# Filler matmuls of TensorE noted only for long planned gaps, no longer for short ones

### What is the reference?

```python
x = x + tanh(g_xattn[0]) * attention0(layernorm(x), ctx, mask)   # 16 heads of 8, 77 keys
x = x + tanh(g_ffn[0])   * relu_ffn(layernorm(x))                # 128 -> 512 -> 128
x = x + tanh(g_xattn[1]) * attention1(layernorm(x), ctx)
x = x + tanh(g_ffn[1])   * moe_top2(layernorm(x))                # 16 experts, a shared one
x = x + tanh(g_xattn[2]) * attention2(layernorm(x), ctx)
x = x + tanh(g_ffn[2])   * moe_argmax(layernorm(x))              # 32 experts
x = x + tanh(g_xattn[3]) * slots_gru(layernorm(x), ctx)          # 3 iterations, one after the other
x = x + tanh(g_ffn[3])   * int8_matmul(layernorm(x))
```

### What does the change do?

A second constant, `FILL_GAP`, replaces `FILLER` as the least planned idle time for which fillers are noted. How many fillers a gap gets is computed as before. Nothing else differs.

```diff
 FILLER = 0.22
+FILL_GAP = 1.0
 FILL_FROM = 20.0
...
             if at > FILL_FROM:
                 (bank, earlier), since = banks.first_free(drained)
                 idle = at - max(free["pe"], since) - FILLER
-                if idle >= FILLER:
+                if idle >= FILL_GAP:
                     fillers[st.key] = bank, earlier, int(idle / FILLER)
```

### What did one profiled run look like?

The page is one execution under the profiler, slowest core; times in us unless marked ns, Lnnn a source line. Parts: engine busy times, 40 slices in busy tenths (PEclk is TensorE's granted clock), DMA queues, the critical chain, the costliest instruction groups (busy, mean ns, idle before and its releaser), DMA issues.

```text
span 345.3 us, 5466 instructions
## 1 busy us (share of the span) xinstructions
PE 313.7 (91%) x2014; PEld 191.7 (56%) x2014; DVE 221.6 (64%) x622; ACT 139.2 (40%) x291; POOL 68.1 (20%) x113
## 2 busy tenths in 40 slices
PE   6899899996699999999999988999999978988982
PEld 2463556482334364556897424468579755756431
DVE  4888842659814278464987827236354888788965
ACT  2245163212455653355102473531143564566340
POOL 7135030324001002000005101002031423131430
PEclk9999999999989999999999999999999997899999
DMA  7960000003000000000000000000000000000002
GB/s 189 329 262 0 2 2 0 3 1 132 0 2 2 0 2 0 0 1 2 0 2 0 3 0 3 0 2 0 0 2 2 0 1 2 0 0 3 0 0 62
DMA packets 6960, 8.71 MB, mean 25 GB/s; under 512 B 3068, under 2 KB 5782, under 8 KB 6678
## 3 DMA queue, kind: packets, MB, share of 16 engines
q1 hardware_dynamic: 6933, 8.37, 7.2%
HBM read 7.84 MB, written 0.52 MB: 24 GB/s over the span
## 4 chain that ended last, share of the span: by engine, by line
PE 63%; DVE 21%; ACT 8%; POOL 4%; issue 3%; DVEq 0%; POOLq 0%; ACTq 0%
PE psum L854 56%; DVE mx L1551 7%; ACT wide L1238 4%; POOL nw L794 2%; PE psum L943 2%; ACT wide L1356 1%; DVE wide L1721 1%; DVE xn L1427 1%; PE psum L981 1%; ACT xn L1297 1%; DVE stats L1414 1%; DVE wide L1720 1%; DVE x L1454 1%; PE psum L1037 1%; PE psum L1029 1%
## 5 line engine op out<-in xcount | busy, mean ns | idle before, releaser
L1551 DVE TENSOR_REDUCE mx<-psum 128x4 f32<-128x308 f32 x96 | 38.3, 470 | 15.7 <-PE psum L854 15.7
L793 POOL TENSOR_SCALAR nw<-mv 128x2 f32<-128x2 f32 x32 | 7.1, 221 | 185.7 <-DVE mv L1417 185.6
L1238 ACT ACTIVATE wide<-psum 128x512 f32<-128x512 f32 x72 | 36.9, 613 | 14.1 <-PE psum L854 13.9
L854 PE MATMUL psum<-xn_t,w_ffn 128*128 128x512 f32 (+1 forms) x88 | 40.2, 595 | 0.0
L1238 ACT ACTIVATE q<-psum 128x512 f32<-128x512 f32 (+1 forms) x36 | 21.3, 594 | 31.3 <-PE psum L854 26.2
L854 PE MATMUL psum<-wide 78*128 78x386 f32 (+1 forms) x56 | 23.0, 544 | 6.0 <-DVE wide L1702 4.8
L854 PE MATMUL psum<-xn_t,early 128*128 128x512 f32 x52 | 26.9, 619 | 0.7 <-ACT xn_t L1238 0.7
L854 PEld LDWEIGHTS psum<-early,wide 128*128 128x128 f32 x192 | 24.3, 191 | 4.5 <-issue 3.8
L854 PE MATMUL psum<-halves 128*128 128x512 bf16 x101 | 25.1, 379 | 0.6 <-DVE wide L1577 0.4
L854 PE MATMUL psum<-early,wide 128*128 128x128 f32 x192 | 24.9, 276 | 0.0
L794 POOL TENSOR_TENSOR nw<-nw,minus_half 128x2 f32<-128x2 f32 x32 | 23.9, 746 | 2.7
(11 more groups left out here) (224 smaller groups left out, 526.2 us busy)
## 6 DMA issues: line engine op xcount, KB each, us to landing
w_ffn<-in_ffn SPq DMA_DIRECT2D x1, 2088.5 KB, 13.3
early<-in_ffn SPq DMA_DIRECT2D x1, 1104.0 KB, 4.9
w_attn<-in_attn SPq DMA_DIRECT2D x1, 640.0 KB, 8.2
w_attn<-in_attn SPq DMA_DIRECT2D x2, 288.0 KB, 6.2
x<-in_x SPq DMA_DIRECT2D x2, 256.0 KB, 3.7
early<-in_ffn SPq DMA_DIRECT2D x1, 512.0 KB, 7.1
out<-x SPq DMA_DIRECT2D x2, 256.0 KB, 2.3
rows<-in_rows SPq DMA_DIRECT2D x1, 468.0 KB, 5.4
```

Source lines behind the costliest of these rows:

```text
L793: link(G.tensor_scalar(nw[:, b, 0, tiles], mv[:, b, tiles, 1], LN_EPS, None, ALU.add))
L854: return nc.tensor.matmul(out_, lhs, rhs, start=start, stop=stop, **kw)
L1238: A.activation(dst, banks.bank(*name)[0:rows_, 0:cols_], fn, **kw).then_inc(drained["act"], 1)
L1551: last = V.tensor_reduce(mx[:, b, t, lane_heads(g)], banks.bank("max", layer, b, t, g)[:, 0:GK].rearrange("p (h k) -> p h k", k=CTX), AX.X ...
```

### What were the times without the change?

| | us |
|---|---|
| median of 3 runs | 347.31 (346.69 to 347.97) |
| time of the profiled execution | 347.13 |
| span of the profiled execution | 345.3 |
| PE busy (matmul) | 313.7 (91%) |
| DVE busy | 221.6 (64%) |
| ACT busy | 139.2 (40%) |
| POOL busy | 68.1 (20%) |

### What was predicted before the run?

Before 320 us, PE was taken to bound where both halves have work, elsewhere a chain between DVE and PE with PE waiting. 347.3 - 0.9 + 2.2 = 348.6 us, forecast as 348.4 us, range 345.7 to 351.5 us.

### What happened to the run time?

Slower: a run takes 0.85% more time than it did.

Over five runs each, the changed kernel takes 350.68 us in the median, the kernel before 346.69 us (346.50 to 347.97). One run of the changed kernel, of 602.03 us at a mean granted clock of 1.00, counts as slow and is left out of what follows; the other four lie between 348.42 and 350.75 us. The ratio of the means, 349.95 to 347.00 us, is 1.0085, with a 95% interval of 1.0046 to 1.0124: slower by about 2.9 us. The profiled execution took 350.68 us, its span is 348.9 us.

The account below looks back on a forecast made before the run.

Parts of the forecast that it names:

- All 40 short-gap fillers go: Of 101 fillers, the 40 in about 20 groups of one to three, in gaps below 1.0 us, all go.
- A gain of 0.9 us: Removing the filler pairs at 64.85 and 210.21 us, some 0.43 us each on the chain of waits, saves about 0.9 us.
- The price of one fall: In the slot iterations, one clock fall lengthens an iteration from 5.57 to 8.20 us, about 2.6 us on the path.
- About half a new fall in the slots: In the slot iterations, idle stretches grow to about 2 us, bringing about half a new clock fall: 0.6 x 2.6 us.
- The attention stretches: In two attention stretches, a quarter to half a new clock fall, cheaper because DVE bounds them: 0.4 x 1.5 us.
- Within half a per cent: Whole-kernel time within 0.5% of before: chance 0.42, against 0.18 for faster and 0.40 for slower by over 0.5%.

### Why was the prediction right in direction and low in size?

The main cause: without fillers in the short gaps of the slot iterations PE sits idle for 1.9 us instead of 1.45 us ahead of the six GRU matmuls of an iteration, TensorE's clock falls from 2.4 to 1.2 GHz there more often and for longer, and these matmuls are on the path. In the traces of all runs six of the eight gaps of 1.84 to 1.89 us were followed by a fall within the six matmuls behind them, two of the seven gaps of 1.45 us, and none of the three that seven fillers had cut to 0.4 us. Leaving out only those 9 of the 40 fillers gave a ratio of 1.0101 (1.0046 to 1.0156), as large as the whole change (1.0085); putting only those 9 back gave 1.0008 (0.9979 to 1.0036). Of the eight traces, the four of kernels whose slot fillers were missing or narrow show a granted clock of 0.80, 0.80, 0.90 and 0.90 from 266 to 318 us, the four of kernels that had them 0.93, 0.93, 1.00 and 1.00. That it is the clock and not the issue of instructions was shown by putting all 40 back at 16 columns instead of 512: 1.0085 again, with the clock as low in the slots as in the changed kernel (0.90 from 266 to 318 us). The fillers change how often the clock falls, and a single run can go either way: without the slot fillers two of four runs took 348.2 us and two 352.4 to 352.5 us, and with only them back three of ten still took 348.8 us or more.

Point by point:

- All 40 short-gap fillers go, and 61 stay. Right.
- A gain of 0.9 us, as the pairs of fillers at 65 and 210 us stand on the chain of waits. Wrong: the gain was nil. A kernel that left out these two pairs and the three fillers at 338 us, with the others in place, ran within 0.05 us of the kernel before at 69, 100, 214 and 342 us. The chain follows one releaser at each step; here an eviction by ScalarE (65 us) and four reductions by VectorE (210 us) ended at the same time as the fillers, and the next matmuls waited for those instead. To count a piece of the chain as gain, the second-latest wait of the next step has to be read as well.
- The price of one fall, 2.6 us, from one iteration of 8.20 against 5.57 us. Too high for the fall that it was read from: an execution in which the clock held (of the kernel with only the slot fillers put back) gained 2.63 us on it by the end of that iteration, but only 1.69 us by the end of the next. The difference comes back in the next gap, where PE then waited 0.50 instead of 1.45 us for VectorE: 2.63 - 0.95 = 1.68 us. Yet the falls of the kernels without full slot fillers lasted longer, about 10 instead of 7 us, and against the same execution they cost more: 3.4 us in the changed kernel, 2.7 us with fillers of 16 columns, 5.0 and 5.4 us for two falls in two others. The mean of these seven falls is 2.6 us, so the figure fits by luck.
- About half a new fall in the slots, 0.6 x 2.6 = 1.6 us. Of the right kind. The profiled execution lost 1.68 us there, but not by a new fall: it had one, as before, only earlier and longer (the six matmuls took 4.12 instead of 2.92 us), so the agreement is luck. Two other kernels without the slot fillers had two falls and lost 3.3 and 3.7 us. Over the runs, leaving out only these fillers cost 3.5 us by the ratio of 1.0101, with an interval from 1.6 us up; so the term was more likely too low.
- The attention stretches, 0.4 x 1.5 = 0.6 us; its 1.5 us was given without a row. The trace of the changed kernel has 1.2 us in the second attention and 0.5 us in the third, at clocks of 0.70 and 0.89; that of the kernel with only the slot fillers back has 0.64 and 0.02 us, at 0.70 and 1.00. Their part in the measured time stays open: in that kernel the ratio was 1.0008, and its interval reaches to 1.0036, or 1.2 us.

The forecast of 348.4 us (its sum was 348.6 us) is 1.1 us above the 347.3 us that it started from; by the ratio the loss was 2.9 us, and between the two profiled executions 3.6 us. The direction was right and the time within the range given. Taking out the gain that didn't come gives 349.3 us; with the attention as the trace has it (1.7 instead of 0.6 us) it would be 350.4 us, so the two together explain most of the gap to the 350.68 us of this execution. "Within half a per cent" was named as likeliest; the interval's lower end (1.0046) leaves that barely possible.

### What carries over to other kernels?

Filler matmuls were worth most here where the work is a strict chain between engines and each gap is followed by matmuls on the path, although each gap was shorter than 2 us; look for the idle time right ahead of a fall of the granted clock rather than for long gaps. A filler on the chain of waits costs nothing if another engine ends at the same time, so check what else the next step waits for before its removal is counted as a gain. Price a fall of the clock at the next point where engines meet, not by the length of the slowed step. And where the clock can fall in one execution and hold in the next, take several runs: what changes is the odds, and one trace shows one outcome.

### What did the runs show of the hardware?

In the attentions and the slots the clock fell although PE was never idle for more than 2.0 us at a time, in the slots with busy groups of some 3 to 5 us in between. The Trainium skill, "TensorE: Matmul & The Clock Gate", section "A second HAM failure mode: psum-queue depth-cycling", says that frequent short idle times between groups of matmuls can be enough to make the clock swing between its two levels; the traces agree, with 1.45 us idle ahead of the fall before the change and 1.88 us after it. Not each such gap ended in a fall: one iteration earlier the clock held behind 1.45 and 1.89 us.

The same instructions with the same fillers didn't meet the same clock in each execution: from 77 to 105 us it was 0.94 in the kernel before and 0.82 in the one that left out only fillers behind 260 us. The kernel before alone, in 19 runs, took 345.07 to 348.86 us at mean granted clocks of 0.964 to 0.984. Where the clock falls is thus not a property of the kernel alone, and one trace of a kernel tells only one of the outcomes. The same page, section "What's actually happening", says that the check isn't tied to the start of the kernel, so that the moment of the change varies from run to run; these runs show that it varies, and not why.

With sixteen columns in place of 512 the clock in the slot iterations was 0.90, as in the changed kernel without short-gap fillers, against 0.93 and 1.00 in traces with two full fillers ahead of the GRU matmuls and 1.00 with seven.
